# Slots' one-hot products: the gate column scaled by ScalarE from a buffered one-hot

## The diff under test

The high one-hot is written to a new tile `place`, in two buffers, and no longer into the gate's half of `hot_high`. DVE still makes the low one-hot and the product with the entry number. The product with the gate leaves DVE: ACT makes it with seven activations per group, one per column, each with that column's gates as its per-partition scale. TensorE waits for both engines.

```diff
--- before.py
+++ after.py
@@ -1347,6 +1347,7 @@
             slot_high = sb("slot_high", [P, ACOLS])
             hot_low = sb("hot_low", [P, 2, COLS, P])
             hot_high = sb("hot_high", [P, 2, COLS, 2, HALVES])
+            place = sb("place", [P, 2, COLS, HALVES])
             held = sb("held", [P, HALVES])
             empty = sb("empty", [P, HALVES])
             column = sb("column", [P, HALVES])
@@ -1371,6 +1372,9 @@
             x1_out = sem("x1_out")
             hot_ready = sem("hot_ready")
             slot_mm = sem("slot_mm")
+            place_ready = sem("place_ready")
+            gates_ready = sem("gates_ready")
+            gates_hot = sem("gates_hot")
             slots_ready = sem("slots_ready")
             fetched = sem("fetched")
             dve = sem("dve")
@@ -1440,6 +1444,7 @@
                 pe.matmul(bank[2][:, EXPERTS:2 * EXPERTS], ones[:], counts[:], start=True, stop=True).then_inc(summed, 1)
                 for g in range(ACOLS // COLS):
                     pe.wait_ge(hot_ready, g + 1)
+                    pe.wait_ge(gates_hot, COLS * (g + 1))
                     for c in range(COLS):
                         n = g * COLS + c
                         mm = pe.matmul(bank[3][:, 0:2 * HALVES], hot_low[:, g % 2, c],
@@ -1466,6 +1471,15 @@
                 a.activation(second[:], second[:], ACT.Exp).then_inc(exp_ready, 1)
                 for n in range(21, NT):
                     rows(n)
+                a.wait_ge(gates_ready, 1)
+                gates = wgt[:].rearrange("p a n -> p (a n)")
+                for g in range(ACOLS // COLS):
+                    a.wait_ge(place_ready, g + 1)
+                    at_least(a, slot_mm, g - 1)
+                    for c in range(COLS):
+                        n = g * COLS + c
+                        a.activation(hot_high[:, g % 2, c, 1, :], place[:, g % 2, c, :], ACT.Identity,
+                                     scale=gates[:, n:n + 1]).then_inc(gates_hot, 1)
 
             @block.vector
             def _(v):
@@ -1523,24 +1537,25 @@
                 link(v.tensor_copy(slot_high[:], pos_i[:]))
                 v.wait_ge(entries, 2)
 
-                gates = wgt[:].rearrange("p a n -> p (a n)")
-
                 def expand(g):
                     c, s = slice(g * COLS, g * COLS + COLS), g % 2
+                    over = lambda a, n: a[:, c].unsqueeze(2).broadcast_to([P, COLS, n])
+                    at_least(v, gates_hot, COLS * (g - 1))
+                    ch.tick(v.tensor_tensor(place[:, s], over(slot_high, HALVES),
+                                            node_ids[:, 0:HALVES].unsqueeze(1).broadcast_to([P, COLS, HALVES]), ALU.is_equal))
+                    ch.settle()
+                    v.sem_inc(place_ready, 1)
                     at_least(v, slot_mm, g - 1)
-                    over = lambda a, n: a[:, c].unsqueeze(2).broadcast_to([P, COLS, n])
-                    ch.tick(v.tensor_tensor(hot_high[:, s, :, 1, :], over(slot_high, HALVES),
-                                            node_ids[:, 0:HALVES].unsqueeze(1).broadcast_to([P, COLS, HALVES]), ALU.is_equal))
-                    link(v.tensor_tensor(hot_low[:, s], over(slot_low, P),
-                                         node_ids.unsqueeze(1).broadcast_to([P, COLS, P]), ALU.is_equal), running=1)
-                    link(v.tensor_tensor(hot_high[:, s, :, 0, :], hot_high[:, s, :, 1, :], over(entry, HALVES), ALU.mult))
-                    link(v.tensor_tensor(hot_high[:, s, :, 1, :], hot_high[:, s, :, 1, :], over(gates, HALVES), ALU.mult))
+                    ch.tick(v.tensor_tensor(hot_low[:, s], over(slot_low, P),
+                                            node_ids.unsqueeze(1).broadcast_to([P, COLS, P]), ALU.is_equal))
+                    link(v.tensor_tensor(hot_high[:, s, :, 0, :], place[:, s], over(entry, HALVES), ALU.mult))
                     v.sem_inc(hot_ready, 1)
 
                 v.wait_ge(exp_ready, 1)
                 link(v.tensor_scalar(first[:], second[:], 1.0, None, ALU.add))
                 link(v.reciprocal(wgt[:, 0, :], first[:]))
                 link(v.tensor_tensor(wgt[:, 1, :], wgt[:, 0, :], second[:], ALU.mult))
+                v.sem_inc(gates_ready, 1)
                 for g in range(ACOLS // COLS):
                     expand(g)
                 v.wait_ge(slot_mm, ACOLS // COLS)
```

## What the kernel has to compute

```python
logits = xt @ Wr + br
probs = softmax(logits)
top_p, top_idx = top_k(probs, 2)
weights = top_p / top_p.sum(axis=-1, keepdims=True)   # the gates
...
y_tok = every expert's two-layer network on every token
sel = take_along_axis(y_tok, top_idx[:, :, None], axis=1)
out = (weights[:, :, None] * sel).sum(axis=1)
```

## Baseline

| what | value |
|---|---|
| median of 3 runs | 2375.6 us (2370.31 to 2379.01) |
| the profiled execution, its own time | 2367.53 us |
| its span in the profile | 2365.7 us |
| busy in the span: PE, DVE, ACT, POOL | 82%, 72%, 33%, 57% |
| first one-hot compare of the slots starts | 1604.68 us |
| a compare to the next group's, late in the stage | 1653.75 to 1657.77 us |
| the last group's matmuls start, and take | 1661.75 us, 2.92 us |
| DVE reads the bank (line 1549) | 1664.70 us |
| first fetch of rows by GpSimd (line 1570) | 1667.47 us |
| first transpose of the experts' stage (line 1684) | 1674.89 us |
| stretch 1604.7 to 1665: busy PE, DVE, ACT | 42.50, 54.00, 0.11 us of 60.30 |
| granted TensorE clock, 1604.7 to 1625, then 1625 to 1665 | 0.80, then 1.00 |

### One profiled run, no edit

How to read it: one execution, slowest core, us unless ns; L and a number is a source line. 1 busy time by engine, 2 the same in 40 slices (tenths; PEclk the granted TensorE clock), 3 DMA queues, 4 the chain that set the end, 5 groups by cost and what they waited for, 6 DMA issues and landing times. The chain is left out here.

```text
span 2365.7 us, 37306 instructions
## 1 busy us (share of the span) xinstructions
PE 1949.0 (82%) x11060; PEld 1696.2 (72%) x11060; DVE 1712.8 (72%) x3400; ACT 770.9 (33%) x1591; POOL 1340.0 (57%) x1134
## 2 busy tenths in 40 slices
PE   4665377777766589999999999976799999999997
PEld 2554244544545478777787877875799999999997
DVE  9677656666667666666666666639799999999995
ACT  1443111111101011111111111241466666666664
POOL 0000177777777557777777777200456665656563
PEclk9677689899988799999999999858899999999998
DMA  6232255555556434444444444314488888888883
GB/s 193 85 111 95 67 151 163 166 159 162 170 181 210 150 100 140 128 128 127 130 128 126 128 129 131 120 68 138 142 233 232 232 232 234 231 233 228 234 225 83
DMA packets 247615, 374.04 MB, mean 158 GB/s; under 512 B 36968, under 2 KB 188141, under 8 KB 247502
## 3 DMA queue, kind: packets, MB, share of 16 engines
q1 hardware_dynamic: 178644, 222.95, 29.5%
q0 software_dynamic: 64096, 145.69, 23.7%
q10 hardware_dynamic: 4762, 4.06, 0.5%
HBM read 305.54 MB, written 67.05 MB: 157 GB/s over the span
## 5 line engine op out<-in xcount | busy, mean ns | idle before, releaser
L483 POOL DMA_INDIRECT b_arena<-gt_d,b_idx x880 | 899.8, 1023 | 313.2 <-issue 258.1
L712 DVE TENSOR_TENSOR g_acc<-g_acc,b_bank 128x256 f32 x880 | 367.2, 417 | 374.7 <-PE b_bank L1160 321.3
L1160 PE MATMUL b_bank<-b_arena,b_hot 128*128 128x256 f32 x1760 | 475.6, 401 | 160.1 <-DMA b_arena<-gt_d,b_idx 92.9
L1160 PEld LDWEIGHTS b_bank<-b_arena,b_hot 128*128 128x128 f32 x1760 | 338.5, 199 | 263.9 <-DMA b_arena<-gt_d,b_idx 112.1
L1663 POOL DMA_INDIRECT out<-b_yw,r_slot_row x112 | 216.9, 1937 | 216.7 <-DVE b_yw L1789 194.0
L1697 PE MATMUL b_bank<-b_part 128*128 128x256 f32 x2688 | 333.9, 284 | 3.7 <-DVE b_part L1793 3.7
L1697 PEld LDWEIGHTS b_bank<-b_part 128*128 128x128 f32 x2688 | 328.6, 193 | 4.0 <-issue 4.0
L1750 ACT ACTIVATE b_hT<-b_bank,w_vec 128x256 f32<-128x256 f32 x448 | 224.3, 501 | 205.7 <-PE b_bank L1697 203.5
L1711 PE MATMUL b_bank<-b_w_hi,b_part 128*128 128x256 f32 x896 | 257.9, 288 | 0.0
L1711 PE MATMUL b_bank<-b_w_lo,b_part 128*128 128x256 f32 x896 | 253.3, 283 | 0.0
L1711 PE MATMUL b_bank<-b_w_hi,b_h_lo 128*128 128x256 f32 x896 | 253.2, 283 | 0.0
(11 more groups left out here) (294 smaller groups left out, 2768.5 us busy)
## 6 DMA issues: line engine op xcount, KB each, us to landing
w_E<-in_ffn_W SPq DMA_DIRECT2D x112, 1024.0 KB, 7.3
b_arena<-gt_d,b_idx POOLq DMA_INDIRECT x880, 2.8
kx_d<-b_groups SPq DMA_DIRECT2D x49, 256.0 KB, 3.5
b_groups<-kx_d SPq DMA_DIRECT2D x7, 1792.0 KB, 9.9
w_b2e<-in_ffn_b SPq DMA_DIRECT2D x56, 128.0 KB, 3.4
g_acc<-in_x SPq DMA_DIRECT2D x7, 896.0 KB, 16.3
xn_d<-b_groups SPq DMA_DIRECT2D x49, 128.0 KB, 1.8
xT_d<-b_groups SPq DMA_DIRECT2D x49, 128.0 KB, 1.8
```

Of the source, the lines that this page charges most:

```text
L483: pool.indirect_dma_start(out=rows[:, i % RING], out_offset=None, in_=gt_d, in_offset=bass.IndirectOffsetOnAxis(ap=idx_s[:, i:i + 1], axis ...
L712: v.tensor_tensor(tile, tile, item_bank(i), ALU.add).then_inc(added, 1)
L1160: pe.matmul(item_bank(i), hot[:, i // UNIT % 2, i % UNIT], rows[:, i % RING], start=True, stop=True).then_inc(summed, 1)
```

## A guess before measuring

The prediction took DVE to bound the stage that the change touches. 13 groups at 4.02 - 3.2 = 0.8 us give 10.5 us, the last group a little more, about 11 us in all: 2364 us, range 2355 to 2373.

## On the chip

The edit hardly moved the run time (-0.47%).

The kernel after the change took 2361.39 us (median of 6 runs, 2355.76 to 2364.39), before it 2371.68 us (median of 6 runs, 2365.52 to 2379.01, with those from before the prediction among them). The ratio is 0.9953 with an interval of 0.993 to 0.9976: faster by 10.3 us, a little under half a per cent; the interval corresponds to 5.7 to 16.6 us.

What follows compares the result with a forecast made beforehand.

Steps and rivals of the forecast that it cites:

- That DVE bounds the stage and that the time comes off the end: Slots' one-hot stage: DVE's four dependent operations take 4.02 us per group; the stage's end releases the row list and experts.
- 3.2 us per group for the three operations left: DVE's compare, low one-hot and entry product, with the compare announced first: 1.1 + 1.0 + 1.1 = 3.2 us.
- TensorE's 2.92 us per batch of 14 matmuls fit under that: Stage's matmuls: a batch takes 2.92 us, still under DVE's 3.2 us per group.
- ACT at 2.6 us per group: Gate product on ACT: seven 112-wide activations at about 0.38 us each make 2.6 us, under 3.2.
- The strongest way to no gain: Small activations don't overlap and cost 0.60 us each; seven need 4.2 us, ACT sets the pace, 2379 us.
- The ends of the stage: First batch waits about 3.8 us for compare, then ACT; at the end ACT finishes about 0.7 us after DVE.
- The sum: Stage's saving: 13 groups at 0.8 us give 10.5 us, the last group a little more, about 11 us in all.
- The time that was named: Whole kernel after the change: 2364 us predicted, with 2355 to 2373 us as the range.
- The likeliest case: Whole kernel: a change within 0.5%, given a chance of 0.53.

## Afterwards

### Why the prediction was right, and what it missed

The main cause: the stage that makes the slots' one-hots was paced by DVE's queue of four dependent operations per group, and the change took one of them, the product with the gate, out of it and gave it to ACT. From group to group it went from 4.02 to 3.25 us, and the whole stage from 60.02 to 50.07 us, which is 9.95 of the 10.3 us by which the kernel's median became lower (2371.68 to 2361.39). With the gate product put back on DVE and the new tile kept, a group took 4.25 us, the stage 62.49 us and the kernel the same time as before, within the noise (ratio 1.0, 0.9985 to 1.0015).

- **That DVE bounds the stage and that the time comes off the end: right.** When DVE started the low one-hot without waiting for its compare, which takes 0.23 us out of its queue, a group fell from 3.25 to 3.01 us and the stage from 50.07 to 47.34 us. The 10.1 us from the reading of the bank to the experts' first transpose didn't change, so nothing behind the stage held it back.
- **3.2 us per group for the three operations left: right.** 3.25 us were measured, 1.12 + 1.01 + 1.12.
- **TensorE's 2.92 us per batch of 14 matmuls fit under that: right late in the stage, wrong at its start.** The 2.92 us are those of the full clock. The first batch ran at a granted clock of 0.50, 1.2 GHz, and took 5.6 us, and DVE waited 1.46 us for it at the third group, 1.30 us more than in an even group. With TensorE kept busy ahead of the stage the clock was full, the wait was gone and the stage 1.30 us shorter. The kernel before had such a wait too, 0.99 us, with a first batch of 4.9 us. By the Trainium skill, page "TensorE: Matmul & The Clock Gate", section "What's actually happening", the throttled clock is the default state and activity of the array releases it. The trace agrees where the matmuls of this stage run: 0.50 and then 0.98. It also shows 0.50 in a stretch before it, from 1560 to 1580 us, in which TensorE was busy the whole time with matmuls of 8 columns between transposes of 128, so the 14.65 us of idle time ahead of the first batch are not what took the clock down.
- **ACT at 2.6 us per group: the direction right, the size off.** Seven activations took 2.06 us, 0.28 us apart and not 0.38. The estimate took the spacing from activations that read both scale and bias from SBUF; the new ones give only a scale per partition. The Trainium skill, page "ScalarE: Activation LUTs", section "What ACT_TABLE_LOAD costs", has 186 ns plus 0.833 ns per element for an activation, about 93 ns more for each operand of that kind, and about 93 ns of overlap between neighbours. As an estimate by that page, 112 elements with one such operand last 372 ns and follow each other every 279 ns: the trace agrees, with a median of 372 ns and 2.06 us for seven. The miss did not touch the time, since ACT has 1.18 us to spare in each group.
- **The strongest way to no gain, that seven activations take 4.2 us and ACT sets the pace: the mechanism is real, its condition was not met.** With every activation made twice, 14 took 3.90 us, a group took 3.90 us, and the kernel was as slow as before (ratio 1.0008, 0.9993 to 1.0024).
- **The ends of the stage.** The first batch came 3.33 us after the first compare, not 3.8, and ACT ended its last group beside DVE (1654.92 and 1654.90 us) and not 0.7 us behind it, both because the activations were shorter. From the last compare to the reading of the bank it is 6.19 us, 6.93 before.

The sum said about 11 us: 10.5 for the 13 steps from group to group, and 0.3 for the last group. Measured were 9.21 us from the first compare to the last (53.09 to 43.88) and 0.74 us from there to the reading of the bank. The first term falls short because a group saves 0.77 and not 0.82 us (10.0 us over 13 steps), and because of the waits at the third and fifth groups, which the even groups of the sum leave out: they cost 1.30 and 0.36 us after the change and 0.84 us before it. The second came out larger because the activations are shorter than priced.

The time that was named, 2364 us, is 2.6 us above the measured median. That comes from where the sum began and not from the gain: it began at 2375.6 us, the median of three runs, where six runs of the same kernel gave 2371.68, 3.9 us less, while the gain was 10.3 us for a forecast of 11. The likeliest case, a change within half a per cent, came true narrowly, at a ratio of 0.9953.

### What to carry to other kernels

Price an operation that moves to another engine twice: what its old queue loses, with the waits and announcements that the new split adds, and what its new queue needs against the pace that is left. Here a 0.97 us operation left. Its removal was worth 4.25 - 3.25 = 1.00 us per group, 0.23 us went back as the hand-over, and the 2.06 us on ACT were free only because they were less than DVE's 3.25. Take TensorE's time per batch from the clock that it is granted in that place: here the first batch took 5.6 us at 0.50, where those at the full clock took 2.9. With the same first batch of 5.6 us, DVE waited 1.46 us for it at 3.25 us per group and 1.92 us at 3.01 us per group: shortening the feeder's queue gives part of its gain back there.

### What was not expected of the hardware

- The hand-over from DVE to ACT costs little where it is received (ACT starts 0.10 us after the compare's end) and more where it is sent: the low one-hot starts 1.12 us after the compare, 0.89 us when it isn't made to wait, so 0.23 us per hand-over are added to DVE's queue. Put behind the low one-hot, while that still ran, the announcement cost nothing that shows: the product with the entry number started 1.01 us after the low one-hot, as it does in the kernel after, where nothing stands between the two.
- In two of these kernels, the kernel after and the one with a busy TensorE, DVE stood still for 0.51 us (0.15 in the other groups) at the fifth group, ahead of the low one-hot, with its inputs and its buffer free. Both have the same code on DVE. In both it lay in a stretch of full DMA traffic: the share was 1.05 from 1616.9 to 1625 us in the one, and 1.07 from 1608 to 1616 us in the other. But full traffic alone doesn't bring it: with the gate product back on DVE the share was 1.09 from 1626 to 1634 us, around its fifth group, and the low one-hot started 0.15 us after the compare as always. In both kernels the stop also ended within 0.12 us of the end of a long issue by SyncE of the store of `z` (1623.63 and 1613.71 us). With the low one-hot started early it didn't show. What it waits for was not found out.
- Code that no kernel here changed ended at different times: the first compare came between 1599.12 and 1609.13 us in the six profiles. A single run, or the spans of two profiles, can't measure an effect of some microseconds here; the length of the stage can, though it isn't the same to the last tenth either: when the clock rises within the first batch (4.9 us long before the change, 5.6 us after it) moves it by some tenths.
